# A gated delta-rule layer on 8 cores: state weights, inverse in PSUM, decays by matmul, gating on GpSimd, a second loop order

## The edit

- Decays: the per-head rows are no longer stored and read from DRAM. GpSimd multiplies a triangle of ones by the log decays (`masked_decays`), TensorE sums them with a second triangle and adds the mask (`decays`), ScalarE takes one exponential of 512 columns per value head, for two heads at a time (`exp_pair`).
- Blocks: the diagonal blocks are taken by matmuls with the identity into PSUM (`diagonal_blocks` on TensorE, `keep_blocks` on ScalarE). The inverse is put together in two PSUM banks (`place_diagonal`, `join_x`, `halves_x`) and copied once. SyncE issues no such copies any more.
- State: weights `wt` (inverse times decayed k) are formed ahead for chunks 1 to 3 (`decayed_k`, `state_weights`), and the recurrence adds `-wt @ state` to `inv @ v` in PSUM. The products of k with the state and the residuals on VectorE are gone.
- Norms: q is not transposed any more; squares are taken in the transposed layout and summed by one-column matmuls (`norms`).
- k is kept in SBUF and weighted on GpSimd; v is scaled on VectorE; the gating is two GpSimd operations.
- Every engine's loop has another order, over steps -6 to 21 instead of -2 to 17. The loads of the expert weights move from ScalarE's queue to SyncE's.

```diff
-            def load_rows(h):
-                if h == 0:
-                    sp.wait_ge(rows_stored, 32)
-                sp.wait_ge(g_done, counts(h)(4))
-                sp.dma_start(sums_row[:, :, :, :].rearrange("p k u t -> p k (u t)"),
-                             g_rows[:, h * U * C:(h + 1) * U * C].unsqueeze(0).to_broadcast([P, 2, U * C])).then_inc(rows_in, 16)
...
-            def diagonal_blocks(h):
...
-                for rows in BLOCKS:
-                    sp.dma_start(bq[rows, :, :], bmat[h % 2][rows, :, rows]).then_inc(diag_in, 16)
-            def place(h):
...
-                for rows in BLOCKS[:2]:
-                    sp.dma_start(invT[rows, :, rows], xqT[h % 2][rows, :, :]).then_inc(half_in, 16)
-                for rows in BLOCKS[2:]:
-                    sp.dma_start(inv[h % 2][rows, :, rows], xq[h % 2][rows, :, :]).then_inc(half_in, 16)
-                for rows in BLOCKS[:2]:
-                    sp.dma_start(inv[h % 2][rows, :, rows], xq[h % 2][rows, :, :]).then_inc(inv_in, 16)
...
+            def norms(h, j):
...
+                for i in range(0 if j else C0, NC_):
+                    at = NORM + i if j else NORM + NC_ + i - C0
+                    done = nc.tensor.matmul(ps[PROJ_BANK[0]][:, at:at + 1], conv[:, j, i * C:(i + 1) * C], cst[:, ONES:ONES + 1],
+                                            start=True, stop=True)
...
+            def decays(h, g):
...
+                bank = ps[INV_BANK[g]]
+                nc.tensor.matmul(bank[:, :], cst[:, AFTER:AFTER + P], gm[h % 2][:, g * NC_:(g + 1) * NC_, :].rearrange("p u t -> p (u t)"),
+                                 start=True, stop=False)
+                nc.tensor.matmul(bank[:, C0 * C:NC_ * C].rearrange("p (u t) -> p u t", t=C), ident,
+                                 cst[:, FUTURE:FUTURE + P].unsqueeze(1).to_broadcast([P, NO, C]), start=False, stop=True).then_inc(dec_ps, 1)
+
+            def diagonal_blocks(h):
+                pe.wait_ge(b_done, counts(h)(2) + 2)
+                for rows in BLOCKS:
+                    done = nc.tensor.matmul(ps[K_BANK][rows, 0:U * Q], cst[rows, IDENT + rows.start:IDENT + rows.stop], bmat[h % 2][rows, :, rows],
+                                            start=True, stop=True)
+                done.then_inc(bq_ps, 1)
...
+            def place_diagonal(h):
...
+                for n, bank in enumerate(INV_BANK):
+                    to = ps[bank][:, :].rearrange("p (u t) -> p u t", t=C)
+                    us = slice(n * NC_, (n + 1) * NC_)
+                    for rows in BLOCKS:
+                        nc.tensor.matmul(to[rows, :, rows], cst[rows, IDENT + rows.start:IDENT + rows.stop], xq[h % 2][rows, us, :],
+                                         start=True, stop=True)
+                    for k in (1, 3):
+                        nc.tensor.matmul(to[BLOCKS[k], :, BLOCKS[k - 1]], zeros[BLOCKS[k], 0:Q], xq[h % 2][BLOCKS[k], us, :], start=True, stop=True)
+                    done = nc.tensor.matmul(to[H:P, :, 0:H], zeros[H:P, 0:H], zeros[H:P, 0:H].unsqueeze(1).to_broadcast([H, NC_, H]),
+                                            start=True, stop=True)
...
             def halves_x(h):
...
-                    done = nc.tensor.matmul(ps[HALF_BANK][0:H, u * H:(u + 1) * H], wh[H:P, u, :], inv[h % 2][H:P, u, H:P],
+                    to, at = ps[INV_BANK[u // NC_]], (u % NC_) * C + H
+                    nc.tensor.matmul(to[0:H, at:at + Q], wh[BLOCKS[2], u, :], xq[h % 2][BLOCKS[2], u, :], start=True, stop=True)
+                    done = nc.tensor.matmul(to[0:H, at + Q:at + H], wh[H:P, u, :], half[H:P, u, :], start=True, stop=True)
...
+            def state_weights(h, g):
...
+                for i in range(1, NC_):
+                    done = nc.tensor.matmul(ps[INV_BANK[g]][:, (i - 1) * C:i * C], kg[:, g, i - 1, :], inv[h % 2][:, g * NC_ + i, :],
                                             start=True, stop=True)
...
             def read_state(h, i):
...
-                nc.tensor.matmul(ps[SCAN][:, 0:REP * P], qkT[h % 2][:, 1, cs], state[:, :], start=True, stop=True).then_inc(ks_ps, 1)
...
+                solve(h, i)
                 for g in range(REP):
+                    done = nc.tensor.matmul(ps[SCAN][:, g * P:(g + 1) * P], wt[:, g, i - 1, :], state[:, g * P:(g + 1) * P],
+                                            start=False, stop=(g == REP - 1))
...
-            def squares_by_token(h, j):
...
-            def take_v(h, j):
...
-            def residual(h, i):
...
-            def gating(h):
...
-            def log_decays(h):
...
-                nc.gpsimd.tensor_tensor(log_d[:, :, :], sums_row[:, 0, :, :],
-                                        prep[:, h, NHI * U:(NHI + 1) * U].unsqueeze(2).to_broadcast([P, U, C]), ALU.add).then_inc(g_done, 1)
...
+            def masked_decays(h, g):
...
+                nc.gpsimd.tensor_tensor(gm[h % 2][:, g * NC_:(g + 1) * NC_, :], cst[:, UPTO:UPTO + P].unsqueeze(1).to_broadcast([P, NC_, C]),
+                                        g_all[:, at:at + NC_].unsqueeze(2).to_broadcast([P, NC_, C]), ALU.mult).then_inc(gm_done, 1)
...
+            def gate_outputs(h):
...
+                nc.gpsimd.tensor_tensor(gated[:, :, :], o[h % 2][:, :, :], z[h % 2][:, :, :], ALU.mult).then_inc(gated_done, 1)
```

More of the change, by code:

```diff
@@ L156, in layer_block @@
         inv128 = sb("inv128", [P, UO])
-        sums_row = sb("sums_row", [P, 2, U, C])
-        log_d = sb("log_d", [P, U, C])
-        decay = sb("decay", [P, U, C])
+        zeros = sb("zeros", [P, H])
+        gm = [sb(f"gm{k}", [P, U, C]) for k in range(2)]
+        decay = [sb(f"decay{k}", [P, U, C]) for k in range(3)]
         decay_b = sb("decay_b", [P, U, C])
@@ L350, in _ @@
[L350 to L357, removed]
@@ new lines, in norms, with k_by_token @@
+                done.then_inc((qnorm_ps, knorm_ps)[j], 1)
+            def k_by_token(h):
+                c = counts(h)
+                if h == 0:
+                    pe.wait_ge(prep_done, PREP)
+                pe.wait_ge(z_done, counts(h - 1)(1))
+                pe.wait_ge(mixed_done, c(4) + 1)
+                for i in range(NC_):
+                    done = nc.tensor.transpose(ps[K_BANK][:, i * C:(i + 1) * C], qkT[h % 2][:, 1, i * C:(i + 1) * C], ident)
+                done.then_inc(ktok_ps, 1)
@@ new lines, in v_by_token, with k_products @@
+            def v_by_token(h, j):
+                c = counts(h)
+                pe.wait_ge(wt_done, c(2) - 1 + j)
+                if h % 2 == 0:
+                    pe.wait_ge(decay_done, counts(h + 2)(2))
+                pe.wait_ge(mixed_done, c(4) + 3 + j)
+                for i in range(NC_):
+                    done = nc.tensor.transpose(ps[INV_BANK[j]][:, i * C:(i + 1) * C], mixed[:, j, i * C:(i + 1) * C], ident)
+                done.then_inc(v_ps, 1)
+            def k_products(h):
+                c = counts(h)
+                pe.wait_ge(ktok_done, c(1) + 1)
+                pe.wait_ge(mixed_done, c(4) + 1)
+                for i in range(NC_):
+                    cs = slice(i * C, (i + 1) * C)
+                    done = nc.tensor.matmul(ps[K_BANK][:, cs], qkT[h % 2][:, 1, cs], qkT[h % 2][:, 1, cs], start=True, stop=True)
+                done.then_inc(kk_ps, 1)
@@ new lines, in q_products @@
+            def q_products(h):
+                c = counts(h)
+                if h == 0:
+                    pe.wait_ge(comb_out, 1)
+                pe.wait_ge(o_done, counts(h - 1)(NO))
+                pe.wait_ge(mixed_done, c(4) + 2)
+                for i in range(C0, NC_):
+                    cs = slice(i * C, (i + 1) * C)
+                    at = (i - C0) * C
+                    done = nc.tensor.matmul(ps[QK_BANK][:, at:at + C], qkT[h % 2][:, 1, cs], qkT[h % 2][:, 0, cs], start=True, stop=True)
+                done.then_inc(qk_ps, 1)
@@ L685, in _ @@
             for s in STEPS:
+                if s == 0:
+                    project(0, 2)
+                if live(s - 1) and s > 1:
+                    merge_w(s - 1, 1)
+                if s == -1:
+                    routing_rows()
+                if s == -4:
+                    project(0, 1)
+                if live(s - 2):
+                    read_state(s - 2, 3)
+                if s == -5:
+                    transpose_x()
+                if s == 20:
+                    down(1, 5)
@@ L735, in _ @@
+                if live(s - 1):
+                    place_diagonal(s - 1)
+                if s == 17:
+                    down(0, 5)
+                if live(s - 1):
+                    join_x(s - 1)
+                if s == -1:
+                    hidden(7)
+                if live(s):
+                    norms(s, 0)
                 if s == 0:
@@ new lines, in _ @@
+                if s == 16:
+                    down(0, 3)
+                if s == -3:
+                    decay_sums()
+                    hidden(2)
+                if s == -2:
+                    hidden(4)
+                if live(s) and s > 0:
```

(267 more changed lines are left out.)

1125 lines of the change are left out of this document (517 added, 608 removed).

## The computation

```python
xn = _layernorm(x)
mixed = silu(causal_conv4(xn @ W_qkv));  q, k, v = split(mixed)      # q, k l2-normalised per token
beta = sigmoid(xn @ W_b);  g = -exp(A_log) * softplus(xn @ W_a + dt_bias)
def step(S, (qt, kt, vt, gt, bt)):                                    # per head, over 512 tokens
    S = S * exp(gt)
    S = S + bt * outer(kt, vt - kt @ S)
    return S, qt @ S
o = o * rsqrt(mean(o * o) + 1e-6) * norm_w * silu(xn @ W_z)
s = o @ W_out
g = silu(moe(xn) + shared(xn))
return x + s * g
```

## The kernel as it stood

| what | value |
|---|---|
| time, median of 3 executions | 733.51 us (731.38 to 770.31) |
| profiled execution, its own time | 770.31 us |
| profiled execution, span of the slowest core | 769.0 us |
| span of the other cores | 712.1 to 767.5 us |
| TensorE matmul busy | 570.1 us (74%) |
| VectorE busy | 427.5 us (56%) |
| ScalarE busy | 338.5 us (44%) |
| GpSimd busy | 235.9 us (31%) |
| chain that ended last, by engine | PE 36%, DMA 22%, POOL 11%, SPq 10%, DVE 10%, issue 7%, ACT 3% |
| largest single item of the chain | DMA sums_row<-g_rows, 18% |

### Profiler output for the unedited kernel

The page is one execution under the profiler, slowest core; times in us unless marked ns, Lnnn a source line. Parts: engine busy times, 40 slices in busy tenths (PEclk is TensorE's granted clock), DMA queues, the critical chain, the costliest instruction groups (busy, mean ns, idle before and its releaser), DMA issues.

```text
span 769.0 us, 20321 instructions; the slowest of 8 cores (712.1 to 769.0 us)
## 1 busy us (share of the span) xinstructions
PE 570.1 (74%) x7887; PEld 422.3 (55%) x7887; DVE 427.5 (56%) x1125; ACT 338.5 (44%) x1004; POOL 235.9 (31%) x328
## 2 busy tenths in 40 slices
PE   2487687488597877768676877777677887788694
PEld 2265555365375655556454655565555565566583
DVE  2355456376565664747455654747457475768212
ACT  2244436255453644444544534544445464543202
POOL 1024124061514233343424042433434243422100
PEclk9998989599987999989899898999899799999797
DMA  8622044511505050704124060506031312210200
GB/s 206 228 63 88 3 109 90 112 52 39 92 10 121 4 126 2 126 3 104 27 51 79 9 122 2 128 3 120 9 84 47 81 49 51 80 41 9 53 1 14
DMA packets 62810, 50.67 MB, mean 66 GB/s; under 512 B 45417, under 2 KB 51451, under 8 KB 62331
## 3 DMA queue, kind: packets, MB, share of 16 engines
q1 hardware_dynamic: 61419, 42.69, 25.3%
q10 hardware_dynamic: 1296, 6.69, 2.9%
HBM read 43.72 MB, written 0.40 MB: 57 GB/s over the span
## 4 chain that ended last, share of the span: by engine, by line
PE 36%; DMA 22%; POOL 11%; SPq 10%; DVE 10%; issue 7%; ACT 3%; POOLq 0%; DVEq 0%; ACTq 0%
DMA sums_row<-g_rows 18%; PE rps L480 6%; PE rps L677 4%; DMA w_in<-in_w_in 3%; POOL log_d L1575 3%; PE rps L529 3%; PE rps L546 3%; PE rps L538 3%; SPq L346 3%; SPq L348 2%; POOL log_d L1583 2%; PE rps L439 2%; PE rps L452 2%; SPq L344 2%; PE rps L619 2%
## 5 line engine op out<-in xcount | busy, mean ns | idle before, releaser
L480 PE MATMUL rps<-xnT,w_in 128*128 128x512 f32 (+1 forms) x256 | 131.7, 644 | 11.8 <-DMA w_in<-in_w_in 11.4
L1276 DVE SCALAR_TENSOR_TENSOR conv<-rps,w_in,conv 128x509 f32<-128x509 f32 (+2 forms) x192 | 129.7, 676 | 17.7 <-ACT conv L908 13.1
L908 ACT ACTIVATE conv<-rps,w_in 128x512 f32<-128x512 f32 x64 | 40.5, 633 | 106.2 <-PE rps L480 106.2
L1648 POOL TENSOR_TENSOR o_t<-o_sq,q_mean 128x4 f32<-128x4 f32 x16 | 3.2, 201 | 251.1 <-ACT o_squares L997 251.1
L480 PEld LDWEIGHTS rps<-xnT,w_in 128*128 128x128 f32 x256 | 50.9, 221 | 44.4 <-issue 29.1
L978 ACT ACTIVATE upd<-rps 128x256 f32<-128x256 f32 x64 | 24.7, 386 | 104.5 <-PE rps L619 104.5
L1575 POOL TENSOR_TENSOR log_d<-sums_row,prep 128x1024 f32<-128x1024 f32 x16 | 30.3, 1896 | 125.0 <-DMA sums_row<-g_rows 125.0
L1593 POOL TENSOR_TENSOR decay_b<-decay,beta_k 128x512 f32<-128x512 f32 x32 | 33.2, 1039 | 110.7 <-DVE beta_k L1291 103.9
L529 PE MATMUL rps<-b_rows,cst 128*128 128x448 f32 x32 | 22.5, 796 | 47.7 <-POOL b_rows L1608 47.7
L619 PEld LDWEIGHTS rps<-resid,inv 128*128 128x128 f32 x192 | 31.6, 215 | 34.2 <-DVE resid L1391 18.3
L1382 DVE COPY inv<-rps 64x512 f32<-64x512 f32 x16 | 10.9, 682 | 67.8 <-PE rps L584 67.8
(11 more groups left out here) (187 smaller groups left out, 1370.8 us busy)
## 6 DMA issues: line engine op xcount, KB each, us to landing
sums_row<-g_rows SPq DMA_DIRECT2D x16, 1024.0 KB, 10.5
w_in<-in_w_in SPq DMA_DIRECT2D x16, 520.0 KB, 6.2
w_z<-in_w_z SPq DMA_DIRECT2D x16, 256.0 KB, 4.8
w_out<-in_w_out SPq DMA_DIRECT2D x16, 256.0 KB, 4.2
wd<-in_ffn_down ACTq DMA_DIRECT2D x1, 2176.0 KB, 26.5
bq<-bmat SPq DMA_DIRECT2D x64, 32.0 KB, 2.1
inv<-xq SPq DMA_DIRECT2D x64, 32.0 KB, 2.3
wg<-comb_rows SPq DMA_DIRECT2D x10, 128.0 KB, 8.4
```

The source lines that it names most:

```text
L480: done = nc.tensor.matmul(ps[PROJ_BANK[j]][:, 0:T - t0], w_in[h % 2][:, k * 4 * P + j * P:k * 4 * P + (j + 1) * P], xnT[:, k, t0:T], start ...
L908: nc.scalar.activation(conv[:, j, span(j)], src, ACT.Copy, scale=w_in[h % 2][:, TAPS + j * KC + KC - 1:TAPS + (j + 1) * KC]).then_inc(conv ...
L1276: nc.vector.scalar_tensor_tensor(dst, src, w_in[h % 2][:, k:k + 1], dst, ALU.mult, ALU.add).then_inc(tap_done, 1)
```

## On the chip

The kernel now needs 19.4% more time.

| | before | after |
|---|---|---|
| median | 751.91 us (731.38 to 774.95, 4 runs) | 876.82 us (874.16 to 878.18, 4 runs) |
| ratio, 95% interval | | 1.1942 (1.1867 to 1.2017) |
| granted clock, mean of a core | 0.897 to 0.926 | 0.842 to 0.858 |
| PE busy | 570.1 us (74%) | 817.3 us (93%) |
| DVE, ACT, POOL busy | 427.5, 338.5, 235.9 us | 410.6, 279.3, 269.1 us |

The kernel became 19% slower. The kernel before has executions near 733 us and others near 772 us, in which some cores end some 40 us later than the rest at a lower clock, and the ratio compares the faster ones. The page after: busy time and clock, then the chain that ended last.

The account below looks back on a forecast made before the run. A SyncE and DMA loop bounds before, TensorE after, at 37 us a head; 16 times 2.5 us is 40 us less, plus some 8 us at the start, from near 733.5 to 685 us (645 to 728 in 8 of 10 cases).

Parts of the forecast that it names:

- the gain that was forecast: Whole kernel: 16 times 2.5 us, 40 us less, and some 8 us less at the start, to about 685 us.
- The old bound: Middle of the kernel: a loop through SyncE and the DMA queue sets about 41 us a head; change cuts it to some 15.
- the waits: TensorE's idle time in each head after the change: 1.5 us.
- the new bound: After the change TensorE bounds the kernel; it was busy 114 of 150 us before, about 31 us a head.
- the decays: Matmuls added on TensorE: 4 records of 512 and 4 of 256 columns, 2.2 and 1.0 us.
- GpSimd's 17 us: GpSimd's work rises to 17 us and stays clear of being the bound.
- placing, diagonal blocks, halves and norms about 5 us, an estimate: Matmuls added on TensorE for these four parts: about 5 us of some 10 us added.
- With TensorE nearly always busy I expect most of that [low clock] back: TensorE's old work after idle stretches ran at 1.2 against 2.4 GHz; most returns, leaving 35.5 us of work a head.
- The sum: TensorE per head: 39 us at the old clock, 35.5 us of work with most of the low clock back.
- The start some 8 us less: Start of the kernel: without the store and read of the decay rows, some 8 us less.
- The way to the other side: Added matmuls cost full 10 us, clock unchanged, queue waits 1 to 2 us: 42 us a head, 770 us; slower had 0.14.
- the forecast of 37 us a head: Pace in the middle of the kernel after the change: 35.5 us of TensorE work and 1.5 us of waits.

## Afterwards

### Why the prediction was wrong

The measured outcome, 19% slower at 876.8 us, comes in the main from one part of the change: the 64-row step of the block inverse (`halves_w`, `halves_x`), which had one 64x64 matmul a unit and has two of different tile shapes, 64x64 and 32x64 (rows by columns of weights), in turn. The step was put back with the rest of the change kept, and it was put alone into the kernel before. Times of the four kernels:

| | one matmul a unit | the mixed pair |
|---|---|---|
| the rest as before | 731.4 to 739.7 us in the three fastest executions, 759.8 to 779.6 us in the others | 880.1 us |
| the rest changed | 759.5 us | 876.8 us |

The pair costs 117 us in the changed kernel and 140 us in the fastest case of the kernel before. With the pair in both, all the rest of the change is worth 3 us. With one matmul a unit, the rest of the change is 3 to 4% slower than the fastest executions of the kernel before, and even with the longer ones or up to 2.6% faster. So the gain that was forecast is missing too, and that has a second cause: TensorE's added work came, and the full clock that was to pay for part of it did not.

The same by head, in us. Work and waits are estimates: the pace times the share of 200 to 650 us in which TensorE was busy or idle. The clock is the mean of that stretch as a share of 2.4 GHz.

| kernel and core | us a head | TensorE busy | TensorE waits | clock |
|---|---|---|---|---|
| before, core 0 (769.0 us) | 41.1 | 31.6 | 9.5 | 0.90 |
| before, core 6 (722.0 us) | 37.8 | 30.8 | 7.0 | 0.96 |
| before, with the pair | 48.0 | 42.9 | 5.1 | 0.77 |
| changed, one matmul a unit | 40.7 | 38.3 | 2.4 | 0.93 |
| changed | 48.1 | 47.1 | 1.0 | 0.84 |
| forecast | 37 | 35.5 | 1.5 | |

The stretches of the kernel before on core 0 and core 6, of the changed kernel with one matmul a unit, and of the changed kernel (PE, PEld, DVE, ACT and POOL busy; the third figure from the end is the clock):

```profile
200.00:650.00 450.00, 346.20 (x5216) 254.31 (x5217) 270.49 (x699) 217.64 (x654) 156.31 (x214) 0.90 0.28 57
```

```profile
200.00:650.00 450.00, 367.23 (x5777) 270.90 (x5776) 304.52 (x781) 240.51 (x723) 177.75 (x246) 0.96 0.23 67
```

```profile
200.00:650.00 450.00, 423.20 (x6255) 313.41 (x6254) 287.91 (x608) 180.79 (x440) 182.97 (x240) 0.93 0.09 28
```

```profile
200.00:650.00 450.00, 440.60 (x5594) 331.08 (x5586) 225.88 (x482) 152.64 (x372) 158.87 (x208) 0.84 0.07 23
```

How the cost of the pair divides was read from two kernels. Grouping the same matmuls by shape took the time from 876.8 to 800.0 us, and having half as many, wider, took it on to 759.5 us: 77 us for the change of shape and 40 us for the number. Twice as many matmuls of one shape took 826.0 us, which gives 66 us for the number and 51 us for the change of shape. The shares are not settled; that both count is.

Directly, a start came every 0.23 us where the shape changed and every 0.12 to 0.14 us where it did not, both at the full clock. The two steps took 9.45 us of a head's 48.1, against 2.2 us of 40.7 with one matmul a unit; that difference of 7.2 us is nearly the whole difference in pace. The Trainium skill, on the page "TensorEngine Tiling (Array Packing)", section "Key Properties", says that changing the tiling mode, not just the tile, drains the engine. The trace agrees, with 0.1 us more between starts at each change of shape.

Point by point:

- The old bound, a loop through SyncE's issues, the 12.9 us of the row load and GpSimd, was read rightly off core 0, but it holds for that core more than for the kernel. TensorE's wait for the end of this loop, on core 0 and then on core 6 of the same execution (200 to 650 us: us in total, times, longest):

```profile
PE rps L529 <- POOL b_rows L1608: 43.3, 10, 6.3
```

```profile
PE rps L529 <- POOL b_rows L1608: 10.3, 8, 2.3
```

  That is 4.0 us a head on core 0 and 0.9 us on core 6, where the row load took 8.2 us (median) and not 10.5. So core 6 had less to win from this loop than the page, which is of the slowest core, suggests. What the change did to the waits came as forecast: 1.0 us a head, and 2.4 us with one matmul a unit, against 1.5.
- That TensorE would be the new bound was right: 93% busy, 89% of the chain. So were the decays (2.0 and 1.2 us a head by busy time, 2.2 and 1.0 forecast) and GpSimd's 17 us.
- The term "placing, diagonal blocks, halves and norms about 5 us, an estimate" is the first step that failed. It names no price for the 16 matmuls a head that the step gained. By the starts in the head that was read the four parts added about 11 us: 7 us of it the doubled step (from about 2.5 to 9.45 us), and 4 us the other three. No row of the kernel before showed what a change of tile shape or 32 columns on 64 rows cost. One row warned a little:

```profile
387.01 1.98 PE L480 MATMUL rps<-xnT,w_in 128*128 128x512 f32 x4
388.83 0.61 PE L619 MATMUL rps<-resid,inv 128*128 128x128 f32 x4
...
404.00 1.14 PE L584 MATMUL rps<-inv,wh 64*64 64x64 f32 x16
```

  A record of 512 columns took 0.455 us, so 64 columns would take 0.057 us, and the 64-column records took 0.07. With 32 columns they then took 0.06 us, twice the 0.028 us of that rate.
- "With TensorE nearly always busy I expect most of that [low clock] back" is the second step that failed, and it was wrong in direction: 0.90 and 0.96 before, 0.84 after, and 0.93 even with one matmul a unit, which alone leaves the time at 759.5 us, far over the forecast of 685. The sum took 3.5 us of 39 back, 9%, where the clock of 0.92 in its own row leaves 8% at most, and the 0.96 of core 6 only 4%. After the change the engine is nearly always busy by the profile, and yet in the head that was read the clock fell in the mixed pairs and stayed at 1.2 GHz for some 14 us of 48. Wide work moved in front of the pairs did not prevent it (886.9 us, clock 0.85).
- "The start some 8 us less" was wrong: the first head reaches the step at 114.4 us, 106.0 to 108.8 before.
- The way to the other side, the added matmuls at their full 10 us and an unchanged clock, had the right sign and stopped at 770 us, as it used the same 5 us for the four parts and let the clock stand.
- With one matmul a unit the forecast of 37 us a head is still 3.7 us short. The 38.3 us of TensorE at a clock of 0.93 are 35.6 us at the full clock by the product, against 35.5 forecast; the clock is most of what it lacked, and the waits are 0.9 us of it. That the work agrees so closely may partly be luck, as it was priced at mixed clocks.

What in the pairs lets the clock fall was not isolated.

### What to carry to other kernels

Cutting a small matmul into smaller ones of another tile shape saves multiplications and can cost time. Here a float32 matmul of 64 columns started every 0.14 us and one of 32 columns every 0.12 us, so half the columns saved little, and it was 0.23 us where the next one had another tile shape. Fill the tile with zeros, or group by shape, before cutting it, and price small matmuls by the spacing of their starts in the trace.

When a wait-bound kernel is made TensorE-bound, read its granted clock where the tiny matmuls stand: a busy engine is no warrant for the full clock. Read the bound on more than the slowest core, too: a wait of 4.0 us a head on one core was 0.9 us on another of the same execution, and a gain forecast from the first is too large for the second.

### What the runs showed of the hardware

- Mixed 64-row and 32-row tiles in turn: a matmul every 0.23 us at 2.4 GHz and 0.35 us at 1.2 GHz. All 64-row, 32 columns: 0.12 and 0.21 us. Grouped by shape, with other weights each time: 0.13 us at 2.4 GHz. All 64-row, 64 columns: 0.07 us a record, 0.14 us a matmul.
- In the head read after the change the clock fell from 2.4 to 1.2 GHz while TensorE was shown busy 2.00 of every 2 us, during matmuls of 32 columns on part of the array, and came back during matmuls of 128 columns. The Trainium skill, page "TensorE: Matmul & The Clock Gate", section "What's actually happening", says that activity releases the throttle and that the clock follows how busy the engine was. Here the profile's busy share did not tell it, and the measurement decides.
- The clock can fall in a kernel whose TensorE still waits: with the pairs alone, the kernel before went from a mean clock of 0.90 to 0.96 down to 0.77 between 200 and 650 us, and from 739.7 us at its fastest to 880.1 us.
